# A transformer stack with its turn loop written out, and softmax reciprocals spread by 32-column matmuls

## The chip, the cores and the metric

One core of a Trainium2 chip runs the kernel. The metric is device time in microseconds, measured over whole executions. The kernel before has a median of 4117.34 us over three runs, 4108.05 to 4117.53.

## The reference

The input X has 8 images (the reference's batch axes flattened) of 512 tokens with 128 features each; every one goes through four layers, each of attention and a feed-forward part with a residual. Three of the four attentions are softmax attentions with 16 heads of width 8, and these are what the change touches. One of them, cut to what matters:

```python
scores = jnp.einsum('bhsd,bhtd->bhst', q, k) / jnp.sqrt(jnp.asarray(D, x.dtype))
w = jax.nn.softmax(scores, axis=-1)
o = jnp.einsum('bhst,bhtd->bhsd', w, v)
o = jnp.transpose(o, (0, 2, 1, 3)).reshape(B, S, H * D)
return o @ Wo.T + bo
```

The softmax's division is by one number for each token and head. The feed-forward parts are experts (8, 8, 16 and 8 of them, the last with a hidden width of 256) with a router.

## The kernel before, in words

The layout is features on partitions, tokens along the row: a tile `x`, `h` and so on is 128 x 512 f32. Two images are worked on together as two *streams*, stream 0 and stream 1, each with its own tiles and four PSUM banks B[0] to B[3]. Four *turns* of two images make eight.

The order of the work is written by hand. On every engine the program of one stream is a Python generator, `stream(i, when)`, which yields after each step; `run_turn` (L161) takes steps of the two streams in turn, so that each engine's queue holds a step of stream 0, a step of stream 1, and so on, in the same order on all engines. Stream 0 runs `LAG` = 20 steps ahead. `begin_turns` (L153) writes the first 20 steps of stream 0 before the loop. Inside the loop `run_turn` writes the rest of stream 0 beside stream 1's beginning, and then the first 20 steps of stream 0's *next* image beside the last 20 steps of stream 1. The loop over the turns is one of the hardware (`Fori(0, TURNS)`, L1481 on TensorE, L1124 on VectorE, L701 on ScalarE), so its body stands once in the program and runs four times. In the fourth pass the next image of stream 0 is image 4, which belongs to stream 1: its first 20 steps are computed once more and nothing uses them.

Engines wait on semaphores that only count up. Since a pass's counts depend on the turn, `Count.value` (L106) makes them an expression with the loop's register: `(turn + stream) * EVENTS[name] + ...`. Each such wait has a register instruction ahead of it (REGISTER_ALU in the order of the instructions), 981 of them in TensorE's loop body, 1021 in VectorE's, 577 in ScalarE's.

Softmax attention (`attention`, L590 on ScalarE, L844 on VectorE, L1229 on TensorE) ends like this. Heads are taken in four groups g of four heads c. The weighted values of a group lie in a 128 x 512 PSUM bank, head c in partitions 32c to 32c+31: eight rows of values and one row with the sum of the exponentials. That layout comes from TensorE matmuls with a stationary operand of 32 columns, four of them side by side (`sums`, L1297). Then:

- TensorE (L1328 to L1332) brings the sums to tokens on partitions: 16 matmuls with four columns into B[2]; signal `den`.
- VectorE (L905) takes the reciprocals of the 128 x 64 sums into `rinv16`; signal `rden`.
- ScalarE (L633 to L636) *widens* them: for each g a copy of 128 x 512 into `z.probs[:, g]`, every reciprocal 32 times in a row; signal `widened`.
- TensorE (L1334 to L1338) waits for each of the four copies and transposes it, four 128 x 128 pieces each, into B[g]; signal `dbroad`. Now each reciprocal stands on the 32 partitions of its head, along the tokens.
- VectorE (L907 to L909) multiplies `osum` of the group with B[g]; signal `onorm`. TensorE waits for all four (L1340).

There are 24 such attentions in the run: three for each image.

The feed-forward part (`ffn`, L578, L817, L1197) goes in blocks of two steps: TensorE multiplies with the gate's weights into B[0]; ScalarE's tanh (L585); VectorE's gate use (L830); TensorE's second product (`up`) into B[2]; VectorE's product (L839); TensorE's third matmul adds the block into B[3]. The last feed-forward part (moe3) has 16 blocks, and stream 1's last 20 steps are in it.

```python
                    act_eng.wait_ge(sems["rden"], act.next("rden"))
                    for g in range(GROUPS):
                        run(z.probs[:, g, :].rearrange("p (t c w) -> p t c w", t=NT, c=4),
                            z.rinv16[:, g].unsqueeze(3).broadcast_to([P, NT, 4, 32]), ACT.Copy).then_inc(*act.tell("widened"))
```

## Time and profile before

| what | value |
|---|---|
| median of three runs | 4117.34 us (4108.05 to 4117.53) |
| profiled execution, its own time | 4107.77 us |
| its span | 4105.9 us |
| granted TensorE clock, mean | 0.88 |
| TensorE busy | 3502.1 us (85%), 16902 matmul records |
| VectorE busy | 2470.0 us (60%) |
| ScalarE busy | 1499.1 us (37%) |
| GpSimd busy | 72.3 us (2%) |

The span is that of the profiled execution, whose own time is about 2 us more. "Busy" leaves out register, branch and semaphore instructions. The granted clock is relative to 2.4 GHz: 1.00 is that level and 0.50 is 1.2 GHz. An f32 matmul with moving data of 512 columns shows as two records, an f32 transpose as one.

### The profile page before, as it was taken

The numbers are of one execution on the slowest core, as the hardware profiler recorded it, in microseconds if no ns is written. First come the engines' busy times: TensorE is split into PE (matmuls) and PEld (weight loads), VectorE is DVE, ScalarE is ACT, GpSimd is POOL, SyncE is SP. The second block draws the span as 40 slices with busy tenths as digits, with TensorE's granted clock in tenths as the row PEclk, the third lists the DMA queues.
The fourth block names the chain that finished last, engine by engine and source line by source line (L and its number), as shares of the span: only waits on it lengthen the run. The fifth ranks groups of instructions, "written<-read, shape, count | busy, mean of one in ns | idle before, by whom it ended". The sixth has DMA issues, their size and how long they took to land.

```text
span 4105.9 us, 53730 instructions
## 1 busy us (share of the span) xinstructions
PE 3502.1 (85%) x16902; PEld 1751.9 (43%) x17078; DVE 2470.0 (60%) x4878; ACT 1499.1 (37%) x2793; POOL 72.3 (2%) x68
## 2 busy tenths in 40 slices
PE   5798998789878898789878989878987888888898
PEld 3434555334443455433444344543344334454243
DVE  4655466755565646665566464667465746566846
ACT  0275411263137531146214743114512465312541
POOL 0000000000000000000000000000000000000000
PEclk7799887899789988799978988889997899979999
DMA  3000000000000000000000000000000000000000
GB/s 101 1 8 7 2 1 16 31 2 6 29 2 7 7 2 16 1 32 2 6 29 2 7 8 1 16 1 32 2 6 29 2 12 3 1 16 0 32 2 8
DMA packets 38072, 49.57 MB, mean 12 GB/s; under 512 B 23439, under 2 KB 28315, under 8 KB 36379
## 3 DMA queue, kind: packets, MB, share of 16 engines
q0 software_dynamic: 6656, 28.31, 2.2%
q1 hardware_dynamic: 31130, 17.65, 1.6%
q8 instruction: 155, 2.54, 0.3%
q14 instruction: 131, 1.07, 0.1%
HBM read 40.97 MB, written 4.98 MB: 11 GB/s over the span
## 4 chain that ended last, share of the span: by engine, by line
PE 63%; DVE 21%; issue 9%; ACT 5%; DMA 1%; DVEq 0%; another core or an unknown queue 0%; SPq 0%; ACTq 0%
PE bank L1133 59%; DVE mx L882 4%; PE bank L1337 2%; PE bank L1155 2%; ACT stacks L616 2%; ACT probs L628 2%; DVE osum L830 1%; DVE stat L735 1%; DVE stat L733 1%; DVE stat L737 1%; DVE mx L879 1%; DVE Vp L868 1%; DMA x<-in_L_attn_X 1%; DVE osum L834 1%; ACT stacks L612 1%
## 5 line engine op out<-in xcount | busy, mean ns | idle before, releaser
L1133 PE MATMUL bank<-stacks 128*128 128x512 bf16 (+3 forms) x2916 | 789.3, 368 | 141.1 <-DVE mx L882 47.1
L628 ACT ACTIVATE probs<-bank 128x512 f32<-128x512 f32 (+3 forms) x1536 | 738.9, 551 | 241.1 <-PE bank L1133 221.9
L882 DVE TENSOR_REDUCE mx<-bank 128x2 f32<-128x1024 f32 x512 | 601.0, 1220 | 154.6 <-PE bank L1133 152.3
L1133 PEld LDWEIGHTS bank<-stacks 128*128 128x128 bf16 x3072 | 276.0, 100 | 789.5 <-ACT probs L628 367.9
L585 ACT ACTIVATE osum<-bank 128x512 f32<-128x512 f32 x296 | 176.7, 597 | 891.9 <-PE bank L1133 890.9
L1133 PE MATMUL bank<-probs,Vp 128*32 128x512 f32 (+3 forms) x3072 | 371.7, 556 | 2.6 <-ACT probs L628 1.5
L1133 PE MATMUL bank<-h,window 128*128 128x512 f32 x640 | 348.5, 631 | 3.5 <-DVE osum L830 3.5
L1133 PE MATMUL bank<-probs,stackb 128*64 128x256 bf16 (+1 forms) x2284 | 307.7, 344 | 39.0 <-DVE Vp L868 33.7
L1133 PE MATMUL bank<-osum,window 128*128 128x512 f32 x576 | 308.9, 623 | 10.3 <-DVE osum L839 10.1
L616 ACT ACTIVATE stacks<-bank,cs 128x512 bf16<-128x512 f32 x384 | 280.2, 788 | 20.8 <-PE bank L1133 16.0
L830 DVE SCALAR_TENSOR_TENSOR osum<-osum,bank 128x512 f32<-128x512 f32 x296 | 202.1, 683 | 140.8 <-ACT osum L585 139.6
L839 DVE SCALAR_TENSOR_TENSOR osum<-osum,bank 128x512 f32<-128x512 f32 x296 | 203.7, 688 | 137.8 <-PE bank L1133 121.1
L564 ACT ACTIVATE sq<-xc 128x512 f32<-128x512 f32 x75 | 47.2, 629 | 619.8 <-DVE xc L743 619.7
L879 DVE TENSOR_REDUCE mx<-bank 128x1 f32<-128x128 f32 (+3 forms) x512 | 214.0, 483 | 88.6 <-PE bank L1133 88.4
L1133 PEld LDWEIGHTS bank<-probs,stackb 128*64 128x64 bf16 (+1 forms) x2304 | 173.3, 120 | 165.4 <-DVE Vp L868 35.3
L1133 PE MATMUL bank<-sq,window 128*128 128x512 f32 x384 | 219.9, 656 | 3.9 <-DVE sq L827 2.5
L612 ACT ACTIVATE stacks<-bank 128x512 bf16<-128x512 f32 x192 | 116.7, 608 | 224.4 <-PE bank L1133 220.2
L1133 PEld LDWEIGHTS bank<-cs,sq 128*128 128x128 f32 x928 | 139.0, 227 | 110.1 <-ACT sq L564 66.8
L1133 PE MATMUL bank<-cs,sq 128*128 128x1 f32 x928 | 141.8, 274 | 50.0 <-ACT sq L564 26.7
L1133 PEld LDWEIGHTS bank<-osum,window 128*128 128x128 f32 x576 | 113.6, 200 | 158.6 <-issue 138.7
L1133 PE MATMUL bank<-x,cs 128*128 128x512 f32 x132 | 98.0, 833 | 85.8 <-DMA x<-in_L_attn_X 36.1
L1155 PE MATMUL bank<-cs,stat 128*128 128x128 f32 x500 | 106.4, 355 | 72.0 <-DVE stat L737 61.9
(211 smaller groups left out, 4071.3 us busy)
## 6 DMA issues: line engine op xcount, KB each, us to landing
window<-in_L_ffn_w POOLq DMA_DIRECT2D x12, 1024.0 KB, 7.0
window<-in_L_ffn_ew POOLq DMA_DIRECT2D x12, 512.0 KB, 6.7
window<-in_L_ffn_w POOLq DMA_DIRECT2D x12, 256.0 KB, 4.1
stacks<-in_constants SPq DMA_DIRECT2D x1, 3072.0 KB
x<-in_L_attn_X SPq DMA_DIRECT2D x9, 256.0 KB, 2.7
out_dram<-osum SPq DMA_DIRECT2D x128, 16.0 KB
stacks<-out_dram SPq DMA_DIRECT2D x8, 256.0 KB, 2.6
window<-in_L_ffn_e_win POOLq DMA_DIRECT2D x4, 512.0 KB, 5.5
```

Source lines behind the costliest of these rows:

```text
L564: run(z.sq[:], z.xc[:], ACT.Square).then_inc(*act.tell("squared"))
L585: run(z.tanh[:, i % 2, :], B[0], ACT.Tanh, scale=0.5).then_inc(*act.tell("tanh"))
L612: run(unit_pair(z.Q), src, ACT.Copy).then_inc(*act.tell("stacked"))
L616: run(unit_pair(z.K[odd]), src, ACT.Identity, scale=C["own"][:, odd:odd + 1], bias=C["carry"][:, odd:odd + 1]).then_inc(*act.tell("stacked"))
L628: run(z.probs[:, 4 * (n % 2) + c, q], B[(4 * n + c) % 3][:, q], ACT.Exp, scale=cfg["scale"]).then_inc(*act.tell("prob"))
L830: stt(s, s, 1.0, B[0], ALU.add, ALU.mult).then_inc(*dve.tell("gate_used"))
L839: stt(z.gated[:, i % 2, :], s, 0.5, B[2], ALU.mult, ALU.mult).then_inc(*dve.tell("gated"))
L879: v.tensor_reduce(z.mx[:, qt, u:u + 1], B[n % 4][:, 0:P * (qt + 1)], AX_X, ALU.max).then_inc(*dve.tell("bank_read"))
L882: v.tensor_reduce(z.mx[:, qt - 1:qt + 1, u], z.bank[:, n % 4 - 1:n % 4 + 1, :], AX_X, ALU.max).then_inc(*dve.tell("bank_read"))
L1133: return t_eng.matmul(out, lhsT, rhs, start=start, stop=stop, **kw)
L1155: ins = t_eng.transpose(bank[:, P * t:P * t + P], stat[:, c:c + 1].broadcast_to([P, P]), C["ident"])
L1337: ins = t_eng.transpose(B[g][:, P * t:P * t + P], z.probs[:, g, P * t:P * t + P], C["ident"])
```

## The change

The hardware loop goes: `run_turns` is called once per engine and writes all four turns out, with the turn as a Python number, so each wait is against a constant. In the last turn stream 1's remaining steps are written alone. ScalarE's widening goes, and with it the signal `widened`. TensorE waits for `rden` itself and makes each 32-partition piece of B[g] with a matmul of its own: the stationary operand is one column of `rinv16` read 32 times (stride zero), the moving operand the 128 x 128 identity. That is 64 matmuls of 128 x 32 by 128 x 128 for an attention in the place of 16 transposes.

```diff
     def value(self, name, count):
-        turn = self.when.turn if self.when else 0
-        if isinstance(turn, int):
-            return turn * EVENTS[name] + count if turn else count
-        return (turn + self.stream) * EVENTS[name] + (count - self.stream * EVENTS[name])
+        return self.turn * EVENTS[name] + count if self.turn else count
...
-def run_turn(stream, first, when, turn):
-    when.turn = turn
-    second = stream(1, When(turn))
-    while advance(first, 1):
-        advance(second, 1)
-    when = When(turn + 1)
-    first = stream(0, when)
-    for _ in range(LAG):
-        advance(first, 1)
-        advance(second, 1)
-    assert not advance(second)
-    return first, when
+def run_turns(stream, first):
+    for turn in range(TURNS):
+        second = stream(1, turn)
+        while advance(first, 1):
+            advance(second, 1)
+        if turn + 1 < TURNS:
+            first = stream(0, turn + 1)
+            for _ in range(LAG):
+                advance(first, 1)
+                advance(second, 1)
+        else:
+            advance(second)
+        assert not advance(second)
...
-                    act_eng.wait_ge(sems["rden"], act.next("rden"))
-                    for g in range(GROUPS):
-                        run(z.probs[:, g, :].rearrange("p (t c w) -> p t c w", t=NT, c=4),
-                            z.rinv16[:, g].unsqueeze(3).broadcast_to([P, NT, 4, 32]), ACT.Copy).then_inc(*act.tell("widened"))
...
+                    t_eng.wait_ge(sems["rden"], pe.next("rden"))
                     for g in range(GROUPS):
-                        t_eng.wait_ge(sems["widened"], pe.next("widened"))
                         for t in range(NT):
-                            ins = t_eng.transpose(B[g][:, P * t:P * t + P], z.probs[:, g, P * t:P * t + P], C["ident"])
+                            for c in range(4):
+                                ins = mm(B[g][32 * c:32 * c + 32, P * t:P * t + P],
+                                         z.rinv16[:, g, t, c:c + 1].broadcast_to([P, 32]), C["ident"])
                         ins.then_inc(*pe.tell("dbroad"))
...
-            with t_eng.Fori(0, TURNS) as turn:
-                ahead, when = run_turn(stream, ahead, when, turn)
+            run_turns(stream, first)
```

On TensorE, at the end of the first attention of stream 0, before (L1133 is the helper of all matmuls, L1337 the transposes; the number behind a name is the stream):

```order
L1133 MATMUL bank_0<-cs,osum_0 128x4 x16
L1335 ISA
L1337 MATMUL bank_0<-cs,probs_0 128x128 x4
L1335 REGISTER_ALU
L1337 MATMUL bank_0<-cs,probs_0 128x128 x4
L1335 REGISTER_ALU
L1337 MATMUL bank_0<-cs,probs_0 128x128 x4
L1335 REGISTER_ALU
L1337 MATMUL bank_0<-cs,probs_0 128x128 x4
L1293 ISA
L1133 MATMUL bank_1<-stacks_1 128x512 x3
```

And with the change, where the helper is L1110:

```order
L1263 MATMUL bank_1<-cs,mx_1 64x128
L1110 MATMUL bank_0<-cs,osum_0 128x4 x16
L1110 MATMUL bank_0<-cs,rinv16_0 32x128 x64
L1110 MATMUL bank_1<-stacks_1 128x512 x7
L1110 MATMUL bank_1<-probs_1,Vp_1 32x512 x4
```

The 64 narrow matmuls stand at one place, with no step of the other stream between them, and the register instructions are gone.

On TensorE, in the last 20 steps of stream 1 in a pass of the loop, before (a piece of it):

```order
L1133 MATMUL bank_1<-h_1,window 128x512
L1167 REGISTER_ALU
L1155 MATMUL bank_0<-cs,stat_0 128x128 x4
L1215 REGISTER_ALU
L1133 MATMUL bank_1<-sq_1,window 128x512
L1133 MATMUL bank_1<-osum_1,window 128x512
L1170 REGISTER_ALU
L1133 MATMUL bank_0<-stacks_0,w_in0 128x512 x3
```

And at the program's end with the change:

```order
L1110 MATMUL bank_1<-wsp_1,selb 128x512
L1110 MATMUL bank_1<-h_1,window 128x512
L1110 MATMUL bank_1<-sq_1,window 128x512
L1110 MATMUL bank_1<-osum_1,window 128x512
L1110 MATMUL bank_1<-h_1,window 128x512
L1110 MATMUL bank_1<-sq_1,window 128x512
L1110 MATMUL bank_1<-osum_1,window 128x512 x2
L195 UNCONDITIONAL_BRANCH
```

Every row for stream 0 is gone from this stretch of the last turn; in the three turns ahead of it they stand as before.

## Rows read from the trace of the kernel before

**Rows 1.** The page: busy time and share of the span by engine.
```profile
PE 3502.1 (85%) x16902; PEld 1751.9 (43%) x17078; DVE 2470.0 (60%) x4878; ACT 1499.1 (37%) x2793; POOL 72.3 (2%) x68
```
**Rows 2.** The page: the chain of work that ended last, by engine.
```profile
PE 63%; DVE 21%; issue 9%; ACT 5%; DMA 1%; DVEq 0%; another core or an unknown queue 0%; SPq 0%; ACTq 0%
```
**Rows 3.** Groups: form, count, busy us, mean ns, idle before, releaser; whole run.
```profile
L1337 PE MATMUL bank<-cs,probs 128*128 128x128 f32 x384 | 86.1, 416 | 34.0 <-ACT probs L635 34.0
L635 ACT ACTIVATE probs<-rinv 128x512 f32<-128x512 f32 x96 | 52.4, 618 | 118.9 <-DVE rinv L905 118.9
...
L1133 PE MATMUL bank<-probs,Vp 128*32 128x128 f32 x256 | 13.6, 285 | 1.5 <-ACT probs L628 1.5
```
**Rows 4.** Timeline, an attention's end, other engines idle: start us, us, instruction.
```profile
274.60 0.56 DVE L905 RECIPROCAL rinv<-bank 128x64 f32<-128x64 f32 x1 [3.73 <-PE bank L1133]
...
275.87 3.67 PE L1337 MATMUL bank<-cs,probs 128*128 128x128 f32 x16 [1.31 <-ACT probs L635]
...
279.59 0.69 DVE L909 TENSOR_TENSOR osum<-osum,bank 128x512 f32<-128x512 f32 x1 [0.16 <-PE bank L1337]
```
**Rows 5.** Timeline, an attention's end beside the other stream's stacking.
```profile
336.93 2.17 ACT L635 ACTIVATE probs<-rinv 128x512 f32<-128x512 f32 x4
337.60 3.67 PE L1337 MATMUL bank<-cs,probs 128*128 128x128 f32 x16 [2.06 <-ACT probs L635]
```
**Rows 6.** Timeline, an attention's end beside the other stream's feed-forward part.
```profile
956.70 3.39 PE L1337 MATMUL bank<-cs,probs 128*128 128x128 f32 x16 [1.21 <-ACT probs L635]
```
**Rows 7.** Windows: us, busy of PE, PEld, DVE, ACT, POOL, granted clock, DMA share, GB/s.
```profile
280.40:283.80 3.40, 3.00 (x10) 0.80 (x15) 0.00 (x0) 2.75 (x6) 0.00 (x0) 0.50 0.22 25
283.80:287.20 3.40, 3.14 (x21) 0.63 (x22) 0.00 (x0) 2.83 (x6) 0.00 (x0) 1.00 0.30 35
...
338.40:341.80 3.40, 3.40 (x16) 2.90 (x15) 2.55 (x4) 0.70 (x2) 0.00 (x0) 0.50 0.03 5
341.80:345.20 3.40, 2.41 (x11) 0.88 (x9) 0.20 (x1) 2.84 (x5) 0.00 (x0) 0.99 0.17 30
```
**Rows 8.** Timeline, four 32-column matmuls with 128 moving columns (L1304).
```profile
471.01 0.43 PE L1133 MATMUL bank<-probs,Vp 128*32 128x128 f32 x8
...
471.37 0.39 PE L1133 MATMUL bank<-stacks 128*128 128x512 bf16 x1
```
**Rows 9.** Timeline, the last pass's end: extra image's load, then the last residual.
```profile
4039.43 1.02 PE L1133 MATMUL bank<-osum,window 128*128 128x512 f32 x2
4044.24 1.13 PE L1133 MATMUL bank<-x,cs 128*128 128x512 f32 x2 [3.78 <-DMA x<-in_L_attn_X]
...
4098.58 2.23 PE L1133 MATMUL bank<-osum,window 128*128 128x512 f32 x4
...
4102.03 0.68 DVE L1110 TENSOR_TENSOR x<-x,bank 128x512 f32<-128x512 f32 x1
```
**Rows 10.** Line L1133 from 4044.2 us on, stream 1's blocks: ns min/median/max, first and last start.
```profile
L1133 PE MATMUL bank<-osum,window x20: 592/592/1061, 4050.4 to 4100.2; 128*128 128x512 f32 x20
...
L1133 PE MATMUL bank<-h,window x18: 590/592/1061, 4045.2 to 4094.2; 128*128 128x512 f32 x18
...
L1133 PE MATMUL bank<-sq,window x18: 592/630/1201, 4048.5 to 4098.2; 128*128 128x512 f32 x18
```
**Rows 11.** Timeline, the first loop end.
```profile
1082.59 0.18 DVE L711 TENSOR_SCALAR wtm<-rank 128x32 f32<-128x32 f32 x1
...
1084.36 0.60 PE L1192 MATMUL bank<-cs,wtm 128*8 128x128 f32 x4 [1.62 <-issue]
```
**Rows 12.** Groups, VectorE: 0 to 60 us (ahead of the loop), 60 to 1100 us (in it).
```profile
L733 DVE TENSOR_TENSOR stat<-stat 128x4 f32<-128x4 f32 x9 | 1.5, 162 | 0.3
...
L733 DVE TENSOR_TENSOR stat<-stat 128x4 f32<-128x4 f32 x81 | 13.1, 162 | 2.8
```
**Rows 13.** Timeline, VectorE: L830 and L839 of one block.
```profile
4039.22 0.69 DVE L830 SCALAR_TENSOR_TENSOR osum<-osum,bank 128x512 f32<-128x512 f32 x1 [0.20 <-ACT osum L585]
...
4040.03 0.69 DVE L839 SCALAR_TENSOR_TENSOR osum<-osum,bank 128x512 f32<-128x512 f32 x1
```

More of the change, by code:

```diff
@@ L89, with __init__ @@
     x_loaded=16, mstaged=96, mstacked=96, ostaged=256, oback=16, x_stored=16, window=192, l2z=1, squared=15,
[L90 to L95 removed]
+    copied=7, part1=5, stacked=72, prob=192, expd=3, tanh=37, l2act=5, centred=9, dve_step=234, rstd=14, normed=9,
+    rotated=2, y=5, resid=8, wtm=4, wsplit=4, masked=16, vready=18, bank_read=140, msplit=3, rden=3, onorm=12,
+    expin=2, gate_used=37, gated=37, weighted=24, l2dve=15, statesb=3, mean=9, var=14, rbroad=14, qkv=3, turned=2,
+    yout=4, logits=4, wT=4, bcast=32, maskused=14, out0=1, proj=5, vtm=3, raised=48, sc1=128, mT=3, sc2=192, pv=48,
+    den=3, dbroad=12, attn_out=1, gate=37, up=37, used=33, dense_out=1, moe1_out=1, l2a=5, state=3, energy=8,
+    l2out=1, moe2_out=1, moe3_out=1,
 )
 class Count:
[L102 to L103 removed]
+    def __init__(self, sems, chain, turn=0):
+        self.sems, self.chain, self.turn = sems, chain, turn
         self.seen, self.made, self.last = {}, {}, None
     def value(self, name, count):
[L107 to L112 removed]
+        return self.turn * EVENTS[name] + count if self.turn else count
     def at(self, name, count):
@@ L484, in stream @@
                 sp_eng.wait_ge(sems["resid"], sp.next("resid", 8))
-                dma(x_out[TURNS * i + when.turn], z.x[:]).then_inc(*sp.tell("x_stored", 16))
+                dma(x_out[TURNS * i + turn], z.x[:]).then_inc(*sp.tell("x_stored", 16))
                 yield
@@ L488, in stream @@
                 sp_eng.sem_inc(shared["paced"], 1)
-            ahead, when = begin_turns(stream)
+            first = begin(stream)
             sp_eng.wait_ge(shared["zeroed"], ZEROED)
@@ L514, in _ @@
                 fill(z.Vp[:, :, :, HD + 1:32], 0.0, "consts")
-            with pool_eng.Fori(0, TURNS) as turn:
-                pool = [Count(z.sems, "pool_step", When(turn), i) for i, z in enumerate(Z)]
-                weights = counts["pool", "window"] = Count(shared, None, When(turn))
+            for turn in range(TURNS):
+                pool = [Count(z.sems, "pool_step", turn) for i, z in enumerate(Z)]
+                weights = counts["pool", "window"] = Count(shared, None, turn)
                 for i in range(STREAMS):
@@ L553, in _, with stream @@
             run = act_eng.activation
-            def stream(i, when):
+            def stream(i, turn):
                 z = Z[i]
                 sems = z.sems
-                act = Count(sems, "act_step", when, i)
+                act = Count(sems, "act_step", turn)
                 counts.setdefault(("act", i), act)
@@ L695, in stream @@
                 yield
-            ahead, when = begin_turns(stream)
+            first = begin(stream)
             act_eng.wait_ge(shared["w_loaded"], 16 * n_loads)
             act_eng.wait_ge(shared["consts"], CONSTS_READY)
-            with act_eng.Fori(0, TURNS) as turn:
-                ahead, when = run_turn(stream, ahead, when, turn)
+            run_turns(stream, first)
         @block.vector
@@ L1111, in stream @@
                 yield
-            ahead, when = begin_turns(stream)
+            first = begin(stream)
             v.wait_ge(shared["w_loaded"], 16 * n_loads)
@@ L1123, in _ @@
             v.tensor_scalar(half_bu, V["L2_attn_bu"], 0.5, None, ALU.mult).then_inc(shared["consts"], 1)
-            with v.Fori(0, TURNS) as turn:
-                ahead, when = run_turn(stream, ahead, when, turn)
+            run_turns(stream, first)
         @block.tensor
@@ L1475, in stream @@
                 yield
-            ahead, when = begin_turns(stream)
+            first = begin(stream)
             t_eng.wait_ge(shared["w_loaded"], 16 * n_loads)
             t_eng.wait_ge(shared["consts"], CONSTS_READY)
-            with t_eng.Fori(0, TURNS) as turn:
-                ahead, when = run_turn(stream, ahead, when, turn)
+            run_turns(stream, first)
         made = {}
```

35 lines of the change are left out of this document (11 added, 24 removed).

## The prediction

> **What bounds the kernel now.** I read the page first. TensorE is busy 85% of the span, VectorE 60%, ScalarE 37% [rows 1], and in the chain of waits 63% is TensorE's [rows 2]. So nearly everything that lengthens TensorE's queue lengthens the run, and what only relieves ScalarE is worth nothing until a TensorE wait on ScalarE is found. The groups of instructions show one: before the transposes of the widened reciprocals (L1337) TensorE sat idle 34.0 us in total, released by ScalarE's copies (L635), which themselves waited 118.9 us for the reciprocal [rows 3]. The timeline then shows three kinds of attention ends, and I price the change kind by kind. TensorE runs its queue in order, so at such an end a longer piece of its work is added in full. Last I read the clock's windows, because the transposes run at 1.2 GHz in most of the 24 ends: 86.1 us for 24 times 16 is 3.6 us an attention [rows 3], as long as the 3.67 us of the one whose clock is shown at 0.50 [rows 4, 5, 7].
>
> **Part 1: the extra image at the end.** In the last pass TensorE finishes a block at 4039.43 + 1.02 = 4040.45, idles 3.78 us for the load of an image that nobody uses, and then computes its first 20 steps beside stream 1's last blocks, until 4098.58 + 2.23 = 4100.81 [rows 9]. Stream 1's own share of that stretch is 18 + 20 + 18 = 56 f32 records, one of which lasts 0.59 us [rows 10]. Two take 1.02 us from the first's start to the second's end [rows 9], so they follow each other at 1.02 - 0.59 = 0.43 us: 56 x 0.43 = 24.1 us. Four bf16 broadcasts of an expert's weights, at half of that pitch, add 0.9 us. Can the stream alone keep TensorE fed? One block needs three f32 matmuls, 2.6 us. The chain gate, tanh, L830, next gate is 1.02 [rows 9] + 0.62 (the mean of a 128 x 512 copy on ScalarE [rows 3]) + 0.69 [rows 13] and three handovers, about 2.45 us, just shorter; I add 1 us for the blocks that also wait for the weighted input. So the work ends near 4040.45 + 26 = 4066.5, 34.3 us earlier. The last residual then no longer stands behind the unused routing on VectorE: before, it began at 4102.03, 1.2 us after TensorE's end [rows 9]. Together **-35 us**. Ends: -36.5 with no stall at all, and -24 if every block took 4 us.
>
> **Part 2: the loop.** At a loop's end VectorE has the router's weights ready at 1082.77, and TensorE starts on them at 1084.36 after 1.62 us in which it waited for nothing the profile shows [rows 11]. Behind that stands the next image's load, which is a store and a load by DMA one after the other and stays. I take half of the stall, 0.7 us, at three loop ends: **-2 us** (0 to -5). The Trainium skill ("Advanced Engine Details and Errata", Control Flow Timing) gives about 108 ns for a compare-and-branch. The trace does not agree, with 1.62 us here; by the page this part would be -0.3 us and the forecast about 2 us higher.
>
> **Part 3: the register instructions.** Some 2,600 a pass go. In chains of short VectorE instructions, each waiting for the one before, the gap is 0.3 us in 9 ahead of the loop (constants) and 2.8 us in 81 inside it (registers): 33 ns and 35 ns [rows 12]. So a register instruction is worked off while its predecessor runs. It shows only where a wait stands ahead of it: between L830 and L839 the gap is 4040.03 - 4039.22 - 0.69 = 0.12 us [rows 13], 0.09 more than the plain 0.035. With 296 such pairs that is at most 26 us of VectorE, an engine with 40% to spare. TensorE rarely waits for it in these blocks. I take **-5 us** (0 to -26).
>
> **Part 4: 16 transposes become 64 narrow matmuls.** The nearest row is four 32-column matmuls with 128 moving f32 columns: 8 records in 13.6 x 8/256 = 0.425 us, each lasting 0.285 [rows 3]. They could not fit if they ran one behind the other: the four lie side by side in the array, in two rounds, the second 0.14 us behind the first. An attention has 16 such pieces of two rounds: 16 x 0.28 = 4.5 us at 2.4 GHz, 9.0 us at 1.2 GHz. The lower bound is the rate of moving columns in the transposes, 3.67/16 at 1.2 GHz or 0.11 us a round at full clock: 3.5 us. The upper one is the 0.36 us from the first record to the next other matmul [rows 8]: 5.8 us. I take 4.5, from the row of the same shape. Reading a column 32 times with stride zero I cost at nothing: the weight loads hide under the moving columns, as they do in that row.
>
> *Kind A*, 16 attentions (those where ScalarE was free for the copies), with nothing else beside them. Before, the reciprocal ends at 275.16, transposes run from 275.87, and the last product ends at 280.28 [rows 4]. The clock stays at 0.50 until 283.8 [rows 7]. Now TensorE starts at 275.2, with no copies between. At 1.2 GHz until 280.4 it does 5.2/0.56 = 9.3 pieces. After a stretch without any idle time I expect the clock at 1.00: the window 338.4 to 341.8, full of transposes (busy 3.40), stood at 0.50 and the next one at 0.99, while 280.4 to 283.8, after an idle stretch, stayed at 0.50 [rows 7]. The other 6.7 pieces take 1.9 us: end 282.3, last product at 283.05, which is 2.8 later. But the 3.0 us of TensorE work that ran at half clock from 280.4 to 283.8 [rows 7] now run at the full one and give back 1.5. Net +1.3 us each, +20.
>
> *Kind B*, 4 attentions beside the other stream's feed-forward part: TensorE is free at 956.70 - 1.21 = 955.49, and the transposes end at 960.09 [rows 6]. Some 4.1 us at half clock give 7.3 pieces, 8.7 more take 2.4: end 962.1, +2.0 each, +8.
>
> *Kind C*, 4 attentions beside the other stream's stacking, where the copies stand in ScalarE's queue behind its work for that stream: TensorE is free at 337.60 - 2.06 = 335.54 [rows 5]. No idle time comes any more, so the clock should be up at 338.4: 5 pieces, then 11 in 3.1 us, end 341.5 against 341.27, and the low clock ends earlier. Net 0.
>
> Together **+28 us** (+4 by the lower bound, with kinds A, B and C at +0.3, +1 and -1; +106 if the clock never comes up, below). ScalarE's 52.4 us of copies [rows 3] are counted in this and in nothing else.
>
> A switch between 32 and 128 columns happens twice per attention more. The row with the narrow matmuls shows the next wide one starting at 471.37, before the last narrow one ends at 471.44 [rows 8]. The Trainium skill ("TensorEngine Tiling (Array Packing)", Key Properties) says that a change of the tiling mode drains TensorE. This row shows no full drain; by the page's rule one would add about 0.28 us, a record's whole length, at 48 switches, and the forecast would be 13 us higher.
>
> **The sum.** -35 - 2 - 5 + 28 = -14. The profiled execution took 4107.8 us, 2 more than its span, so the forecast is **4094 us**. That execution lies at the fast end of the three runs shown (4108.05) and 9.6 below their median.
>
> **The rivals.** *The clock stays low* under the narrow matmuls, because each fills a quarter of the array's columns. For it: the clock is low at these ends already, and nothing shows a whole window of such matmuls. Against it: they run four at a time, and the clock returned after a window full of transposes. Then the pieces take 9.0 us everywhere: kind A ends at 284.2 against 279.54, kind B at 964.5 against 960.09, kind C at 344.6 against 341.27, in sum 16 x 4.7 + 4 x 4.4 + 4 x 3.3 = 106 us, and the time is 4107.8 - 42 + 106 = **4172**. It decides from 42/24 = 1.75 us lost per attention. *The matmuls run one behind the other*, since all four read the same moving tile: 128 records at 0.11 us, 14 us at best, 9.5 more each, **4294** or more. Nothing in rows 3 or 8 speaks for it. *The narrow matmuls are cheap*, at the lower bound, with 10 us more from the registers: 4107.8 - 35 - 2 - 15 + 4 = **4060**. *The tail is slow*: stream 1 alone at 4 us a block saves 24 instead of 35, **4105**. That the change is not what it says I can leave out: the order of the instructions shows the 64 matmuls and the missing stream 0.
>
> **How the numbers follow.** About 0.3%, 12 us, is what a measurement of this kernel can tell. Forecast 0.50, with its own range 4078 to 4112; cheap 0.17; slow tail 0.14; low clock 0.16; serial 0.03. Faster: four fifths of the forecast's case (0.40) and the cheap one (0.17), 0.57. Same: the rest of the forecast's and the slow tail, 0.24. Slower: 0.19. The range goes from the cheap case, 4060, to a clock that stays low at half of the ends, 4094 + 78/2, some 4135. The likeliest time stays 4094.
>
> **What would show it.** Steps right: about 26 us between the last residual of stream 0 and the end; no 3.78 us wait there; the narrow matmuls' 24 stretches at 6 to 7.5 us each, with the clock at 1.00 in their second half; no TensorE wait on a ScalarE copy; unchanged 35 ns gaps on L733. Wrong: stretches of 9 us at 0.50 (low clock), of 14 us (serial), or a total below 4060, which would mean that constant waits are worth far more than these gaps say.

## The result and the profile after

The changed kernel takes 4051.53 us (median of 4 runs, 4030.97 to 4062.18) against 4112.69 us for the kernel before (4 runs, 4095.51 to 4117.53) on the same chip: a ratio of 0.9853 [0.9803, 0.9902], 61 us less. Run again later (after_again below) it gave 0.9847 [0.9829, 0.9865]. The forecast was 4094 us with a range from 4060 to 4135: the sign was right, and the time lies just below the range. The profiled execution took 4062.18 us.

The page of after, busy time and the chain by engine (against [rows 1, 2]), and then its span and granted clock:

```profile
PE 3498.9 (86%) x19492; PEld 1774.5 (44%) x19672; DVE 2445.7 (60%) x4807; ACT 1441.3 (35%) x2689; POOL 71.6 (2%) x68
PE 64%; DVE 24%; ACT 6%; issue 3%; another core or an unknown queue 1%; DMA 1%; SPq 0%; DVEq 0%; ACTq 0%
```
```profile
core 0: 4060.3 us, clock 0.893
```

TensorE's busy time is the same as before to 3 us: the first 20 steps of an image are gone, and the exchange of transposes for narrow matmuls adds 3,072 - 384 = 2,688 matmul records. What fell is its idle time, from 4105.9 - 3502.1 = 603.8 to 561.4 us. In the chain, "issue" fell from 9% to 3%.

Two groups of after over the whole run (count, busy, mean ns, idle before, releaser); the first answers to [rows 3]:

```profile
L1110 PE MATMUL bank<-cs,rinv 128*32 128x128 f32 x3072 | 133.7, 356 | 10.4 <-DVE rinv L883 10.4
L817 DVE SCALAR_TENSOR_TENSOR osum<-osum,bank 128x512 f32<-128x512 f32 x296 | 203.5, 687 | 114.9 <-PE bank L1110 59.5 <-issue 25.3 <-DVE osum L808 24.7
```

L1110 is the helper of all matmuls (L1133 before), L817 and L808 are L839 and L830 of before. The narrow matmuls are busy for 133.7 us, 5.6 us an attention, where the transposes took 86.1; the idle time ahead of them is 10.4 us where it was 34.0. The first is 47.6 more, the second 23.6 less.

The timeline of one attention's end in after, the one of [rows 4] (start, us, instruction):

```profile
275.43 0.56 DVE L883 RECIPROCAL rinv<-bank 128x64 f32<-128x64 f32 x1 [4.15 <-PE bank L1110]
276.05 5.77 PE L1110 MATMUL bank<-cs,rinv 128*32 128x128 f32 x128 [0.65 <-DVE rinv L883]
278.05 0.69 DVE L887 TENSOR_TENSOR osum<-osum,bank 128x512 f32<-128x512 f32 x1 [2.06 <-PE bank L1110]
279.75 0.69 DVE L887 TENSOR_TENSOR osum<-osum,bank 128x512 f32<-128x512 f32 x1 [1.02 <-PE bank L1110]
281.02 0.69 DVE L887 TENSOR_TENSOR osum<-osum,bank 128x512 f32<-128x512 f32 x1 [0.58 <-PE bank L1110]
281.90 0.69 DVE L887 TENSOR_TENSOR osum<-osum,bank 128x512 f32<-128x512 f32 x1 [0.18 <-PE bank L1110]
```

VectorE's four products follow TensorE's four groups of four pieces. The second comes 1.70 us behind the first, and the fourth 0.88 us behind the third, half of it: the clock rose in between. That is 0.43 us a piece at 1.2 GHz and 0.22 at 2.4 GHz. The windows say the same (us, busy of PE, PEld, DVE, ACT, POOL, granted clock, DMA share, GB/s):

```profile
276.00:279.40 3.40, 3.35 (x64) 3.11 (x68) 0.69 (x1) 0.00 (x0) 0.00 (x0) 0.50 0.03 9
279.40:282.60 3.20, 2.42 (x72) 2.07 (x64) 2.07 (x3) 0.00 (x0) 0.00 (x0) 0.85 0.00 0
```

The timeline of the tail in after: stream 0's last matmuls, its last residual, two of stream 1's blocks, and the last rows of the run.

```profile
4024.95 1.88 PE L1110 MATMUL bank<-osum,window 128*128 128x512 f32 x4
...
4027.69 0.68 DVE L1088 TENSOR_TENSOR x<-x,bank 128x512 f32<-128x512 f32 x1
...
4031.39 0.69 DVE L808 SCALAR_TENSOR_TENSOR osum<-osum,bank 128x512 f32<-128x512 f32 x1 [1.42 <-ACT osum L568]
4032.11 0.69 DVE L817 SCALAR_TENSOR_TENSOR osum<-osum,bank 128x512 f32<-128x512 f32 x1
...
4034.19 0.69 DVE L808 SCALAR_TENSOR_TENSOR osum<-osum,bank 128x512 f32<-128x512 f32 x1 [0.79 <-ACT osum L568]
4034.91 0.69 DVE L817 SCALAR_TENSOR_TENSOR osum<-osum,bank 128x512 f32<-128x512 f32 x1
...
4055.39 1.12 PE L1110 MATMUL bank<-osum,window 128*128 128x512 f32 x2 [0.41 <-DVE osum L817]
4056.55 0.69 DVE L1088 TENSOR_TENSOR x<-x,bank 128x512 f32<-128x512 f32 x1 [1.22 <-PE bank L1110]
4057.27 0.36 SPq L469 DMA_DIRECT2D out<-x  x1
```

From the end of stream 0's last matmuls, 4026.83, TensorE's work goes on for 29.7 us, to 4056.51; before it went on for 60.4 [rows 9]. One block starts 4034.19 - 4031.39 = 2.80 us after the one before it, and stream 1's last ten blocks all keep to 2.80 to 2.84 us: 1.02 + 0.60 + 0.69, and the rest handovers and waits. The gap from L808 to L817 is 4032.11 - 4031.39 - 0.69 = 0.03 us, where L830 to L839 had 0.12 [rows 13].

### The profile page after: what moved, and what is told of

It is laid out like the page before. It is cut to its first block, busy times and chain, and to the rows that moved or that the text cites. A ratio compares the mean times of both kernels' runs of the same rounds, so it can differ in the third digit from the quotient of the medians.

```text
span 4060.3 us, 48646 instructions
## 1 busy us (share of the span) xinstructions
PE 3498.9 (86%) x19492; PEld 1774.5 (44%) x19672; DVE 2445.7 (60%) x4807; ACT 1441.3 (35%) x2689; POOL 71.6 (2%) x68
## 4 chain that ended last, share of the span: by engine, by line
PE 64%; DVE 24%; ACT 6%; issue 3%; another core or an unknown queue 1%; DMA 1%; SPq 0%; DVEq 0%; ACTq 0%
PE bank L1110 62%; DVE mx L860 5%; ACT stacks L599 2%; ACT probs L611 2%; DVE mx L857 2%; PE bank L1132 2%; DVE osum L817 1%; DVE osum L808 1%; DVE stat L711 1%; DVE stat L713 1%; DVE Vp L846 1%; DVE stat L715 1%; DVE xc L721 1%; DVE osum L812 1%
## 5 line engine op out<-in xcount | busy, mean ns | idle before, releaser
L1110 PE MATMUL bank<-stacks 128*128 128x512 bf16 (+3 forms) x2912 | 778.9, 364 | 140.0 <-DVE mx L860 46.3
L1110 PEld LDWEIGHTS bank<-stacks 128*128 128x128 bf16 x3072 | 274.5, 99 | 778.8 <-ACT probs L611 366.2
L1110 PE MATMUL bank<-probs,Vp 128*32 128x512 f32 (+3 forms) x3072 | 368.2, 551 | 2.6 <-ACT probs L611 1.5
L1110 PE MATMUL bank<-h,window 128*128 128x512 f32 x640 | 346.8, 628 | 3.2 <-DVE osum L808 3.2
L1110 PE MATMUL bank<-probs,stackb 128*64 128x256 bf16 (+1 forms) x2284 | 305.2, 343 | 36.7 <-DVE Vp L846 32.2
L1110 PE MATMUL bank<-osum,window 128*128 128x512 f32 x576 | 302.8, 612 | 8.7 <-DVE osum L817 8.7
L808 DVE SCALAR_TENSOR_TENSOR osum<-osum,bank 128x512 f32<-128x512 f32 x296 | 201.9, 682 | 155.3 <-ACT osum L568 154.8
L817 DVE SCALAR_TENSOR_TENSOR osum<-osum,bank 128x512 f32<-128x512 f32 x296 | 203.5, 687 | 114.9 <-PE bank L1110 59.5
L1110 PEld LDWEIGHTS bank<-probs,stackb 128*64 128x64 bf16 (+1 forms) x2304 | 172.5, 120 | 163.4 <-DVE Vp L846 33.8
L1110 PE MATMUL bank<-sq,window 128*128 128x512 f32 x384 | 214.4, 641 | 6.3 <-DVE sq L805 4.9
L1110 PEld LDWEIGHTS bank<-cs,sq 128*128 128x128 f32 x896 | 134.4, 227 | 104.0 <-ACT sq L547 62.8
L1110 PE MATMUL bank<-cs,sq 128*128 128x1 f32 x896 | 137.1, 274 | 48.7 <-ACT sq L547 27.0
L1110 PEld LDWEIGHTS bank<-osum,window 128*128 128x128 f32 x576 | 111.9, 197 | 153.3 <-issue 136.1
L1110 PE MATMUL bank<-x,cs 128*128 128x512 f32 x128 | 92.2, 810 | 85.9 <-DMA x<-in_L_attn_X 36.1
```

Of the source, the lines that this page charges most:

```text
L808: stt(s, s, 1.0, B[0], ALU.add, ALU.mult).then_inc(*dve.tell("gate_used"))
L817: stt(z.gated[:, i % 2, :], s, 0.5, B[2], ALU.mult, ALU.mult).then_inc(*dve.tell("gated"))
L1110: return t_eng.matmul(out, lhsT, rhs, start=start, stop=stop, **kw)
```

## The experiments

The runs stood in five series, each with its own runs of the kernel before on the same chip; ratios are to those. 0.001 of a ratio is 4.1 us. Granted clocks differ from chip to chip too: the kernel before had a median of 0.878 in the first series and 0.874 in the third, so a clock is compared with that of its own series where that is possible.

**1. Which part of the change gives what.** *turns_extra_image* writes all turns out and leaves the rest alone: copies, transposes, and the image that nobody uses. *only_turns* leaves that image out too. *only_narrow* keeps the loop and takes the reciprocals from the narrow matmuls. *after_again* is the changed kernel.

```diff
 turns_extra_image, in run_turns of after (and the copies and transposes of before):
-        if turn + 1 < TURNS:
-            first = stream(0, turn + 1)
-            for _ in range(LAG):
-                advance(first, 1)
-                advance(second, 1)
-        else:
-            advance(second)
+        first = stream(0, turn + 1)
+        for _ in range(LAG):
+            advance(first, 1)
+            advance(second, 1)
```

> As the one before, but the last turn keeps the first 20 steps of an unused image beside stream 1's last blocks, so that only the loop and its registers are gone. Theory T: -7 us, ratio 0.998, the same within noise. Rival R: -20 us or more, ratio 0.995 or less. In the profile the stretch from stream 0's last residual to the end is near 62 us as in the kernel before, against 29 without the extra image.

> The turns written out, but with ScalarE's copies and the 16 transposes of the kernel before. Theory T: nearly all of the gain stays, ratio 0.989 to 0.991 (-37 to -45 us). Rival N (the narrow matmuls themselves win, since TensorE no longer waits 34 us for the copies and the clock returns sooner): half of the gain goes, ratio 0.992 or more (-33 us, the tail alone). Rival R (constants in place of registers are worth far more than the gaps say): 0.986 or less.

> The hardware loop with its registers and the unused image, and only the 64 narrow matmuls in the place of copies and transposes. Theory T: within 0.3% of before, ratio 0.997 to 1.003, since each stretch of narrow matmuls is 1.5 to 2 us longer than the transposes and the clock returns sooner after it. Rival N: -15 us or more, ratio 0.996 or less. My forecast on record had +28 us, ratio 1.007.

> The changed kernel once more, as the yardstick of this series. Theory T (the tail is worth some 34 us, everything else together some 12): ratio near 0.988. Whatever the theory, a ratio outside 0.980 to 0.992 would mean that the first comparison was off.

Measured: turns_extra_image 4086.63 us, 0.9942 [0.9925, 0.9959]; only_turns 4052.08 us, 0.9857 [0.9839, 0.9876]; only_narrow 4113.56 us, 1.0009 [0.9995, 1.0024]; after_again 4052.5 us, 0.9847; before 4113.39 us.

So the loop and its register instructions are worth 24 us, give or take 7 (7 had been forecast), the image at the end 4086.6 - 4052.1 = 34.5 us (35 forecast), and the narrow matmuls nothing (28 more had been forecast), with the loop (1.0009) and without it (4052.1 against 4052.5). Theory T of this series was too low as well: it had only_turns at 0.989 to 0.991 and turns_extra_image at 0.998, and what came is rival R, that constants in the place of registers are worth far more than the gaps seemed to say. Where did the narrow matmuls' longer work go? Page and clock of only_narrow, beside [rows 1]:

```profile
PE 3521.6 (86%) x19586; PEld 1782.9 (43%) x19766; DVE 2469.5 (60%) x4878; ACT 1447.0 (35%) x2697; POOL 72.4 (2%) x68
```
```profile
core 0: 4109.1 us, clock 0.890
```
```profile
L1129 PE MATMUL bank<-cs,rinv 128*32 128x128 f32 x3072 | 131.7, 353 | 10.4 <-DVE rinv L901 10.4
```

Their group is busy for 45.6 us more than the transposes [rows 3], but TensorE as a whole for 19.5 more only: the other 26 us came back in other instructions, which ran at a higher clock (0.890 against 0.88 in the mean of the run; in the medians of the series 0.889 against 0.878). TensorE's idle time fell by 603.8 - 587.5 = 16.3 us. 19.5 - 16.3 is the 3 us by which the spans differ.

**2. Do the four narrow matmuls of a piece run side by side?** *narrow_by_head* has the same 64 matmuls in another order: all four pieces of one head's 32 partitions in a row, then the next head's.

```diff
-                        for t in range(NT):
-                            for c in range(4):
+                        for c in range(4):
+                            for t in range(NT):
```

> The changed kernel with the 64 narrow matmuls of a group in the order of heads: four pieces of one head, then four of the next, so that neighbours in the queue use the same 32 columns of the array. Theory (the narrow matmuls are cheap because four neighbours in different columns run side by side): a stretch takes 128 records at 0.11 us, 14 us at 2.4 GHz, some 9 us more than now, ratio to before near 1.035. Rival (order does not matter, since TensorE starts whatever column group is free): ratio 0.985 as the changed kernel.

Measured: 4138.94 us, 1.0064 [1.0045, 1.0083], 86 us more than the kernel after. The group and the same attention:

```profile
L1110 PE MATMUL bank<-cs,rinv 128*32 128x128 f32 x3072 | 225.3, 303 | 10.4 <-DVE rinv L883 10.4
275.09 10.11 PE L1110 MATMUL bank<-cs,rinv 128*32 128x128 f32 x128 [0.65 <-DVE rinv L883]
```

225.3 / 24 = 9.4 us an attention against 5.6. Neighbours in the same 32 columns of the array do not overlap as those in four different quarters do. The theory had the sign, but with 14 us an attention and a ratio of 1.035 it had the size far too high: the rest overlaps even so. The same work costs 3.8 us more an attention, 92 us in sum, nearly all of which is in the time (86). This is the rival that was called serial; the order in the program decides it, and the change has the order in which it does not hold.

**3. The copies, and the idle time ahead of them.** *narrow_copies_kept* is the kernel after with ScalarE still making the widened copies; TensorE doesn't wait for them (VectorE does, ahead of its fourth product, so that the tile isn't overwritten). In *narrow_waits_copy* TensorE waits for each group's copy, and does not read it.

```diff
 narrow_copies_kept against the kernel after (with ScalarE's four lines below):
+                        if g == GROUPS - 1:
+                            v.wait_ge(sems["widened"], dve.next("widened", GROUPS))
```
```diff
 narrow_waits_copy against the kernel after:
+                    act_eng.wait_ge(sems["rden"], act.next("rden"))
+                    for g in range(GROUPS):
+                        run(z.probs[:, g, :].rearrange("p (t c w) -> p t c w", t=NT, c=4),
+                            z.rinv16[:, g].unsqueeze(3).broadcast_to([P, NT, 4, 32]), ACT.Copy).then_inc(*act.tell("widened"))
...
-                    t_eng.wait_ge(sems["rden"], pe.next("rden"))
                     for g in range(GROUPS):
+                        t_eng.wait_ge(sems["widened"], pe.next("widened"))
```

> The changed kernel, but ScalarE still makes its 96 copies, which nobody reads; VectorE waits for them ahead of the fourth product, TensorE doesn't. It tells what ScalarE's relief is worth apart from TensorE's. Theory (ScalarE has time to spare, and only TensorE's wait for the first copy mattered): ratio to before 0.985 to 0.987, as the changed kernel. Rival (the 52 us of ScalarE time hold up the other stream's work): ratio 0.989 or more.

> The kernel after, in which ScalarE still makes the widened copies, and TensorE waits for each group's copy ahead of its narrow matmuls, without reading it. So the 24 stretches get back the idle time in front that the transposes had. Theory (the pause in front keeps the clock at 0.50 for longer, and that is what the change gave back): 1.2 to 2 us an attention, 30 to 50 us more than the kernel after, ratio 0.992 to 0.997. Rival (only the wait itself of about 0.65 us an attention in the 20 ends where ScalarE is free or nearly so counts): 10 to 16 us more, ratio 0.988 to 0.989, with as much time at half clock as after.

Measured: narrow_copies_kept 4062.33 us, 0.9869 [0.9854, 0.9884], some 7 to 9 us more than after, which the intervals don't tell from nothing. narrow_waits_copy 4092.37 us, 0.9924 [0.9911, 0.9937], 0.0055 or 23 us more than with the copies alone, some 30 more than after. Its group and its clock, and the clock of narrow_copies_kept:

```profile
L1114 PE MATMUL bank<-cs,rinv 128*32 128x128 f32 x3072 | 134.8, 358 | 34.0 <-ACT probs L618 34.0
```
```profile
core 0: 4091.1 us, clock 0.888
```
```profile
core 0: 4055.8 us, clock 0.895
```

The idle time ahead of the group is back at the 34.0 us of [rows 3], 23.6 more than in after, and that is near the 23 us measured. The rival had the wait itself at 10 to 16 us, where the rows say 23.6; the ratio, 0.9924, lies in the range of the theory of a pause that keeps the clock low. The clock is lower, 0.888 against 0.895, but the two runs were on different chips, where the kernel before had 0.874 and 0.877 in the median, so only part of that is the edit's. Between the two profiles TensorE's idle time rose by 580.9 - 564.9 = 16.0 us and its busy time by 3510.2 - 3490.9 = 19.3. So the wait and the clock both have a part, and how much each has this run doesn't show.

**4. Whose loop is it?** 24 us for loop and registers was more than three times the forecast. First *loop_own_wait_last*: the kernel before, with VectorE's wait for its own last instruction moved behind the waits for other engines in the feed-forward part (in moe2's blocks, where L834 stands between L830 and L839, ahead of both), so that its register instructions have more time.

```diff
-                        v.wait_ge(*dve.own())
...
                         v.wait_ge(sems["up"], dve.at("up", up0 + i + 1))
                         if i >= 2:
                             v.wait_ge(sems["used"], dve.at("used", used0 + i - 1))
+                        v.wait_ge(*dve.own())
                         stt(z.gated[:, i % 2, :], s, 0.5, B[2], ALU.mult, ALU.mult).then_inc(*dve.tell("gated"))
```

> The kernel before, loop and registers and all, with one edit on VectorE: in the feed-forward block the wait for its own L830 stands behind the waits for the other engines, so that the register instructions are worked off while L830 runs. Theory R1 (the 24 us that the loop costs are mostly this one place: 296 pairs whose gap was 0.12 instead of 0.035 us): the gap falls to 0.035 us and the time by 15 to 20 us, ratio 0.995 to 0.9965. Rival R2 (the cost lies in the loop's ends and in register instructions spread over all engines): ratio 0.998 to 1.001, whatever the gap.

Measured: 4115.24 us, 0.9991 [0.9972, 1.001]. To read it, one has to know where the gap is exposed at all. In the trace of before VectorE goes straight from L830 to L839 in 232 of the 296 blocks. In 139 of these the wait for TensorE's product ends later than the registers are worked off, as here, where the gap is 0.43 us:

```profile
4034.84 0.68 DVE L830 SCALAR_TENSOR_TENSOR osum<-osum,bank 128x512 f32<-128x512 f32 x1
4035.95 0.69 DVE L839 SCALAR_TENSOR_TENSOR osum<-osum,bank 128x512 f32<-128x512 f32 x1 [0.43 <-PE bank L1133]
```

In 77 it is the 0.12 us of [rows 13], and in 16 it is short already. The other 64 blocks are moe2's and have two gaps each, from L830 to L834 and from there to L839, of which 64 and 52 are of 0.12 us. So 77 + 64 + 52 = 193 gaps are exposed, at 0.123 us in the median, 0.088 more than plain: 17.0 us in sum, and not 26. In loop_own_wait_last they fell to 0.104 us only, and to 0.035 just ahead of L839 in moe2's blocks, some 7 us in sum, which the interval can't tell from nothing. The run hardly made the difference that it was for, and decides nothing.

Then the turns of single engines written out in the kernel before, the extra image kept. Each edit is this line at the engine's place:

```diff
-            with v.Fori(0, TURNS) as turn:
+            for turn in range(TURNS):
```

> The kernel before with VectorE's turns alone written out; all other engines keep their loops and the extra image is computed as before. Written out for all engines this was 0.9942, 24 us. Theory R1 (those 24 us are mostly VectorE's register instructions, 0.088 us in each of its waits behind a short instruction in the feed-forward chain): ratio 0.995 to 0.996, 16 to 20 us less, and the gap between L830 and L839 falls from 0.123 to 0.035 us. Rival R2 (they are the loop ends of TensorE and the registers of the other engines): 0.999 or above, under 5 us, although the gap falls to 0.035 as well.

> The kernel before with the turns of all engines but VectorE written out, the extra image kept: the complement of the run before. R1: ratio 0.998 to 0.999, 4 to 8 us less, the gap L830 to L839 stays at 0.123 us. R2: 0.995, about 20 us less. If the two runs add up to much more or less than 24 us, the waits of the engines hide one another.

> The kernel with all turns written out and the extra image kept, once more, beside the two runs that follow. If the gains of the two parts overlap (theory), it comes out as in its first series, 0.993 to 0.995. If they add and its first run lay too high (rival), 0.987 to 0.990, 40 to 50 us less than before.

> The kernel before with TensorE's turns alone written out. Theory T (the 23 us without VectorE are TensorE's, whose queue holds the most register instructions ahead of its waits, and its loop end of 1.62 us): 0.994 to 0.996. Rival (they come from several engines together, or from the clock): 0.998 or above.

> The kernel before with ScalarE's turns alone written out. Theory T: 0.999 to 1.001, since ScalarE's instructions mostly wait for TensorE and its register instructions run meanwhile. Rival (ScalarE's waits stand in the chain, exposed as VectorE's are): 0.996 or less.

> VectorE's turns alone written out, once more. If the gain is VectorE's gap of 0.088 us in its chain: 0.991 to 0.995 as before. If it is 0.997 or more, the first series lay off.

> All turns but VectorE's written out, once more. If that gain is real and overlaps VectorE's: 0.993 to 0.996. If the first series lay off, or the gain was the clock's luck: 0.997 to 1.000, as for TensorE and ScalarE alone.

> Only the turns of the two queues that issue transfers (SyncE and GpSimd) written out. If the transfers' issue is what gave all_but_vector_written its gain: 0.994 to 0.996. If not: 0.999 to 1.001.

| turns written out | ratio | repeated on another chip |
|---|---|---|
| all engines | 0.9942 [0.9925, 0.9959] | 0.9911 [0.9884, 0.9938] |
| VectorE alone | 0.9929 [0.9913, 0.9944] | 0.9942 [0.9923, 0.9962] |
| all but VectorE | 0.9945 [0.9931, 0.996] | 0.9967 [0.9955, 0.9979] |
| TensorE alone | 0.9996 [0.9982, 1.0009] | |
| ScalarE alone | 0.9992 [0.9973, 1.0012] | |
| SyncE and GpSimd alone | 0.9986 [0.9972, 1.0] | |

VectorE alone gives 24 to 29 us, the whole 24 to 37. All the others give 14 to 23, though none of them alone gives more than 6. The repeats 0.9911 and 0.9967 both lie between the two ranges that had been named for them, and so speak clearly for neither theory. The groups of L839 in vector_written_only and in all_but_vector_written show what differs, beside L839 of before, which is the third:

```profile
L839 DVE SCALAR_TENSOR_TENSOR osum<-osum,bank 128x512 f32<-128x512 f32 x296 | 203.4, 687 | 127.8 <-PE bank L1133 67.0 <-issue 28.7 <-DVE osum L830 26.8
```
```profile
L839 DVE SCALAR_TENSOR_TENSOR osum<-osum,bank 128x512 f32<-128x512 f32 x296 | 203.6, 688 | 131.7 <-PE bank L1133 115.2
```
```profile
L839 DVE SCALAR_TENSOR_TENSOR osum<-osum,bank 128x512 f32<-128x512 f32 x296 | 203.7, 688 | 137.8 <-PE bank L1133 121.1
```

With VectorE's turns written out the gaps of 0.123 us ahead of L834 and L839 are gone, and 0.035 us stands in their place, as in after; in all_but_vector_written they are there as before, 192 of them. The pages and clocks then show two different gains, first of vector_written_only and then of all_but_vector_written:

```profile
PE 3507.1 (86%) x16902; PEld 1760.3 (43%) x17078; DVE 2466.3 (60%) x4878; ACT 1498.2 (37%) x2793; POOL 71.4 (2%) x68
```
```profile
core 0: 4093.8 us, clock 0.880
```
```profile
PE 3483.5 (85%) x16902; PEld 1736.2 (42%) x17078; DVE 2470.0 (60%) x4878; ACT 1498.4 (37%) x2793; POOL 71.4 (2%) x68
```
```profile
core 0: 4094.4 us, clock 0.889
```

VectorE's turns take 603.8 - 586.7 = 17.1 us of idle time from TensorE, as much as the 193 gaps make; the runs of this part that keep VectorE's loop have 604 to 611 us, where their profiles hold as many matmul records (16902). The other engines' turns take none (610.9 us idle); there TensorE is busy 18.6 us less at a higher clock. The second execution of that kernel had 0.884, and its gain was smaller too.

The rest of VectorE's gain goes with the clock. The profile of before, at 0.880, is of another chip; on the chip of these two runs the kernel before had a mean of 0.8745, vector_written_only 0.8792 and all_but_vector_written 0.8847. Among that chip's eleven runs of before, 0.001 less of the clock goes with 2.4 us more (a straight line through them). By that estimate the clock is worth 11 of the 28 us between the means of VectorE's run and before, and 17 are left; of the 22 us of all_but_vector_written nothing is left. In the repeats, with the slope of that chip (2.1 us), 18 of 25 us and 4 of 15 are left.

So theory R1 holds in its kind for VectorE's part, which came out above its 16 to 20 us by what the clock gave. Its claim of 4 to 8 us for the rest does not: that is 14 to 23 when VectorE keeps its loop, and little on top of VectorE's. Theory T, that it is TensorE's alone, fell. VectorE's own loop ends are no rival: across each of the three, the lead of its profile over that of before changes by some 1 us at most. Two things stay open: through which step the queues move the clock, and by which path the gaps reach TensorE, whose waits behind L839 shrank by 1.8 us only (10.1 to 8.3), and most of all behind L737 of the layer norm (61.9 to 56.6).

The loop end was looked at in the same runs. TensorE's matmul on the router's weights in all_but_vector_written, at the place of [rows 11]:

```profile
1074.64 0.18 DVE L711 TENSOR_SCALAR wtm<-rank 128x32 f32<-128x32 f32 x1
...
1074.88 0.60 PE L1192 MATMUL bank<-cs,wtm 128*8 128x128 f32 x4 [0.66 <-DVE wtm L711]
```

It starts 0.06 us after the weights, where it took 1.59 us [rows 11]. But tensor_written_only writes out the same queue and measures 0.9996: the load of the next image stands behind it either way.

**5. A version that beats both.** In after, TensorE's idle time ahead of the matmuls on a freshly loaded image is still what it was. *prefetch* is the kernel after with two image tiles per stream, the next image loaded in mid-turn.

```diff
-            z.x = own("x", [P, S])
+            z.xs = [own("x", [P, S]), own("xb", [P, S])]
...
+                if turn + 1 < TURNS:
+                    sp_eng.wait_ge(sems["x_loaded"], sp.at("x_loaded", 16))
+                    dma(z.xs[(turn + 1) % 2][:], x_in[TURNS * i + turn + 1]).then_inc(sems["x_loaded"], 16)
```

> The changed kernel with two tiles for x in each stream, the next image being loaded in the middle of the turn before, which the written-out turns make a matter of an index. TensorE waited 36.1 us in all for these loads, 8.6 of them for the very first. Expected: the six later waits of 3 to 4 us go, -20 us against the changed kernel, ratio to before near 0.980. Rival (something else is late at the same place, the store of the last residual or the router's weights): 0.984 to 0.986.

Measured: 4023.69 us (4015.63 to 4024.58), 0.9764 [0.975, 0.9779], against the kernel after's 0.9847 some 34 us less, where 20 had been expected. The group of the matmuls on x, first of after and then of prefetch:

```profile
L1110 PE MATMUL bank<-x,cs 128*128 128x512 f32 x128 | 92.2, 810 | 85.9 <-DMA x<-in_L_attn_X 36.1 <-DVE x L1071 35.0 <-DVE x L983 5.3
```
```profile
L1114 PE MATMUL bank<-x,cs 128*128 128x512 f32 x64 | 44.2, 779 | 36.0 <-DVE x L1075 17.5 <-DMA x<-in_L_attn_X 10.3 <-DVE x L987 3.0
...
L1114 PE MATMUL bank<-xb,cs 128*128 128x512 f32 x64 | 40.7, 722 | 24.7 <-DVE xb L1075 17.5 <-DVE xb L987 2.9 <-DVE xb L934 2.2
```
```profile
core 0: 4022.6 us, clock 0.898
```

The two tiles x and xb split the group in prefetch. The idle time ahead of both is 36.0 + 24.7 = 60.7 us where it was 85.9, and the waits for the load are 10.3 us where they were 36.1. The run's idle time fell by 561.4 - 550.4 = 11 us and its busy time by 26.7, at a clock of 0.898 against 0.893: so part of the gain came as a higher clock. That it is the clock that was not lost behind a pause fits, but isn't shown.

## Why the prediction was wrong, step by step

- *What bounds the kernel*: right. Taking ScalarE's copies away relieved TensorE mainly where it waited for them (narrow_waits_copy: 23 us, at 23.6 us more of idle time ahead of the narrow matmuls; the copies alone 7 to 9 us, within the noise).
- *Part 1, the extra image, -35*: right in size and mechanism. Measured -34.5. Between the two profiles TensorE's stretch shrank by 60.4 - 29.7 = 30.7 us, where 34.3 was forecast: it lasts 29.7 and not 26, in good part since the period of the ten blocks is 2.8 us instead of 2.6. So the sign that was named, about 26 us from stream 0's last residual to the end, came out at 4060.3 - 4027.7 = 32.6. Between TensorE's end and the span's end it is 3.8 us now and was 5.1. The slow tail (blocks of 4 us) didn't come.
- *Part 2, the loop ends, -2*: too small to be told from nothing, and tensor_written_only agrees (0.9996). The stall of 1.62 us is gone, as the step says, and the load behind it stayed. The Trainium skill ("Advanced Engine Details and Errata", Control Flow Timing) had 108 ns for a compare-and-branch; the rows had 1.62 us and now 0.06 us, and the time doesn't show which of them is the branch.
- *Part 3, the register instructions, -5*: **this step failed.** The gap of 0.09 us ahead of L839 was read rightly, and so was its mechanism, exposed only where the wait is ready. The sum then took -5, because VectorE has 40% to spare and "TensorE rarely waits for it in these blocks". VectorE's turns alone measured 24 to 29 us. 17.1 us of that is idle time of TensorE, and the 193 exposed gaps make 17.0; the rest goes with a higher clock. By these sums VectorE's spare 40% hid nothing of the gaps, though the path from them to TensorE's idle time stays open. The bound of 26 us was itself miscounted: it took one exposed gap for each of the 296 blocks, where 139 blocks wait for TensorE longer and moe2's 64 have two. That 26 lies near the time measured is luck. The share of busy time was the wrong view. The chain of waits was nearer, but its shares are no prices either: "issue" fell from 9% to 5% with VectorE's turns written out, which is 4% of 4106 or 160 us, for 24 to 29 us of time. The prediction's own last sign, a total below 4060, pointed at this step, and it came.
- *Part 4, the narrow matmuls, +28*: **this step failed too**, by 24 to 28 of the 47 us between the forecast gain of 14 and the 61 measured; parts 2 and 3, with 24 measured for 7, have most of the rest. The mechanism was right and the size was off. The piece was taken at 0.28 us from the eight records of the one row of its shape, and it is 0.22 us at full clock, nearly the lower bound of 3.5 us an attention (16 x 0.22). The row had two rounds of four with a start and an end; in a long row of them those ends overlap. What kind A gives back at the higher clock was forecast at 16 x 1.5 = 24 us, and 26 came back. By the lower bound the sum said +4, and the runs say +4 (from -2 to +10) with the loop and 0 without it. That the clock comes up in the second half of the stretch was right (0.50, then 0.85).
- *The tiling mode*: the Trainium skill ("TensorEngine Tiling (Array Packing)", Key Properties) has a drain at each change of the mode, 13 us in the sum by the forecast. The trace of after shows a short pause, at an attention of kind B:

```profile
954.34 0.39 PE L1110 MATMUL bank<-cs,rinv 128*32 128x128 f32 x8
```
```profile
954.44 0.28 PE L1110 MATMUL bank<-cs,rinv 128*32 128x128 f32 x4
954.66 0.70 PE L1110 MATMUL bank<-sq,window 128*128 128x512 f32 x1
```

  The last two rounds of four records start 0.11 us apart, and the wide matmul starts 0.21 us after the last round, 0.10 later than a further round would. The same 0.21 us stands at all eight ends at which an f32 matmul follows that waits for nothing. At the four ends of kind C, where a bf16 matmul follows, it is 0.44 us, 0.33 later than a further round, and there the record ends leave a gap as well:

```profile
344.17 2.10 PE L1110 MATMUL bank<-probs,stackb 128*128 128x512 bf16 x9 [0.16 <-issue]
```

  At the other twelve ends the next matmul waits for VectorE. At the eight beginnings without a wait the first round comes 0.13 us late. So the trace agrees with the page that a change costs something, but 8 x 0.10 + 4 x 0.33 + 8 x 0.13 = 3 us is exposed in all, by this estimate, and not 13. It is inside the 0 us of the whole exchange. The prediction had read from a record's end that a wide matmul starts before the last narrow one is over; the starts are the better measure.
- *The rivals*: the cheap case (0.17) is the one that came, at 4060: its Part 4 was right (+4), and its loop and registers, -17, were still 7 short of the 24. The low clock didn't come (0.85 in the second half of the stretch). The serial one exists in part, in another order of the same matmuls, at 9.4 us and not at 14.
- *The range*: its low end stood at the cheap case's own time. With both bounds that the prediction had worked out, registers at -26 and matmuls at +4, it would have been 4107.8 - 35 - 2 - 26 + 4 = 4049, and the range would have held the 4051.5. With the 17 us that the exposed gaps make it is 4058, and the rest of the way is the clock, which the sum had no term for in Part 3.

## What to carry to other kernels

A wait against a register's value between two short instructions of the same engine can cost time although the engine is idle for 40% on average. Count the pairs in which the wait is already fulfilled, not all pairs, and price these in full: 193 gaps made 17 us here, and the time fell by 24 to 29. Four 32-column matmuls into four different quarters of the array run side by side, and the same four in the same quarter don't: loop over the quarters innermost. On a TensorE-bound kernel a longer piece of work that starts sooner may cost nothing, if the matmuls around it then run at a higher clock: in only_narrow 26 of 46 us came back that way.

## What the runs showed of the hardware

- In the order by head 64 matmuls took 9.4 us, not the 14 us that full serialisation at 0.11 us a record gives: neighbours in the same columns still overlap in part. With the quarters innermost, a round of four records starts every 0.11 us at 2.4 GHz.
- The time of one and the same kernel scatters with the granted clock: the four runs of after had 4031 us at 0.903 and 4062 us at 0.893. Differences under some 10 us need the ratio over many runs.
- Handovers between engines did not change with the loop: the median from a VectorE instruction's end to the TensorE instruction that waited for it is 0.055 us with registers and with constants. Register instructions cost nothing where the wait ends late, and 0.09 us where it was ready (193 gaps of 0.123 us in before, against 0.035 us with constants).
